# Latent attention: the softmax maxima from 64-row products, the two heads of a pair in two row groups of TensorE

## The chip, the cores and the metric

The kernel runs on one core of one Trainium2 chip, as one program of eight stages. The metric is device time in microseconds (us), the median of several executions. Before the change it is 3894.61 us, the median of 3 runs (3887.56 to 3901.64).

## The reference, cut to what matters

The program is a chain of eight residual blocks on x of 2 x 1024 tokens with 256 features. The change touches the first block alone, a cross attention whose queries are the 1024 normed tokens of a batch and whose keys and values are 77 context tokens and these same 1024 tokens (1101 keys), with 16 heads of 64:

```python
q = ln @ Wq                                     # ln: the normed x, 1024 tokens
kv_input = jnp.concatenate([xn, ln], axis=-2)   # xn: the normed context, 77 tokens
k, v = jnp.split(kv_input @ Wkv, 2, axis=-1)    # heads of 64
logits = jnp.einsum('bhld,bhsd->bhls', q * scale, k * scale)
w = softmax(logits)
out = jnp.einsum('bhls,bhsd->bhld', w, v)
x = x + out.reshape(B, L, 1024) @ Wo
```

The softmax is taken as exp(logit - m) / sum with a number m per query. Any m near the row's maximum gives the same quotient, so m need not be exact.

## The kernel before, in words

**Units.** `latent_attention` (line 201) works in 16 units; a unit is one pair of heads (hp, 8 of them) of one batch (b). Features of the pair's head j lie in the 64 partitions OWN[j], the other 64 are OTHER[j]. A unit n runs the attention of its own pair (`body`, line 407) and prepares the next unit m = n + 1: its query, key and value projections and its maxima. `units` (line 255) emits the prologue, which prepares unit 0, then the bodies; the middle ones are a hardware loop. The last body prepares nothing.

**Operands.** Products of queries and keys are taken of numbers split into a high and a low part, typed F32R. `q_one` holds q_hi in OWN[j] and a copy of it in OTHER[j]. `k_one` holds k_hi in OWN[j] and k_lo in OTHER[j]. So one product of 128 rows of the two gives q_hi k_hi + q_hi k_lo. `q_two` and `k_two` hold q_lo, k_hi, and in row AUX[j] the negated maximum against ones, which a second product adds.

**Maxima.** For each head j and each of 8 query tiles (qt) the 1101 keys are cut into 3 pieces of 367 (PIECE; 368 columns, PW, are computed). That makes 48 pieces per unit (PIECES). `maxima` on TensorE (line 345, product L355) writes piece i into bank MAX_BANKS[i % 3], which are banks 3, 6, 7. Piece 0 waits for k_second, pieces 1 and 2 for v_ready, and piece i from 3 on for the reduction of piece i - 3. VectorE (`prepare_k`, L564) reduces each piece to one column of `part_max`, then all to `nmax` (L567). TensorE transposes it (`rows`, L361), VectorE copies it (L570), and SP's queue sends it by DMA into q_two's rows for the next unit.

**A body on TensorE, in program order.** For each of 9 key tiles (kt) there are 4 halves (head j, 512 queries). A half is two score products of 512 columns, L432 (128 rows of k_one and q_one) and L434 (k_two, q_two), then `more()` twice. Each `more()` issues one piece of the next unit's maxima, from kt = 3 on; 6 x 4 halves of 2 pieces are the 48. After the halves of kt come the values of kt - 1 (L383, 8 products, 64 columns of weights each, two heads in two column groups). In kt 0 to 2 the projections (L309, L329, L332, L341) and the former unit's output product (L372) stand among the halves. After kt = 8 come `rows`, the last values and the denominators (L395).

**The other engines.** ScalarE takes each half's exponential (L514) and copies the projections out of PSUM (L479, L484, L489, L494). GpSimd sums the exponentials over key tiles (L621). VectorE splits (L541, L553, L558), copies (L547, L561), adds the output to x (L575), reduces the maxima, and normalises (L588). The order on every engine is the order written out in its function; semaphores join them, and SP's DMA queue only loads weights and sends the rows of maxima.

**A stage further on.** Stage F's attention (line 1661 on) has heads whose rows lie in 64 partitions. Its score products L1713 and maxima products L1667 are of 64 rows each, in pairs of two row groups, of F32R operands and 512 columns. L1653 and L1654 are products of 128 rows and 512 columns of such operands, L1659 and L1648 others of 128 rows.

Of the kernel before, what the change touches and what calls it, by code (L numbers as in the profile page):

```python
# [10 lines left out]
AX = mybir.AxisListType  # L11

P = 128
# [186 lines left out]
def latent_attention(nc, consts, x, a, ctx_n, w_qkv, w_o, t, zeros, slots_zeroed):  # L201
# [12 lines left out]
    PIECE = KEYS // 3  # L214
    PW = PIECE + 1
    KT = S // P + 1
    QT = S // P
    UNITS = 2 * QT
    RING = 3
    assert PIECE * 3 == KEYS and PIECE % 2  # L220
    OWN = [slice(0, DH), slice(DH, P)]
    OTHER = [slice(DH, P), slice(0, DH)]
    AUX = [DH, 0]
    MAX_BANKS = (3, 6, 7)
    DEN_BANKS = (3, 6)
    PIECES = 3 * UNITS
    with ExitStack() as stack:
        sc = Scope(nc, stack, "A")
        wqkv = sc.sb("wqkv", [P, 3, C, P])
# [1 line left out]
        q_one = sc.sb("q_one", [P, 2, 2, S], F32R)  # L231
        q_two = sc.sb("q_two", [P, 2, 2, S], F32R)
        k_one = sc.sb("k_one", [P, 2, 2, KEYS + 1], F32R)
# [4 lines left out]
        part_max = sc.sb("part_max", [P, UNITS, 3])  # L238
# [5 lines left out]
        ps = sc.psum()  # L244
# [3 lines left out]
        s = {n: sc.sem(n) for n in names.split()}  # L248
# [56 lines left out]
        def _(pe):  # L305
# [7 lines left out]
            def project_q(m, b):  # L313
                if b == 0:
                    pe.wait_ge(s["in_loaded"], 8 * m + 16)
                wait(pe, s["logden_ready"], 2 * m - 2)
                project(0, b).then_inc(s["q_ps"], 1)

            def project_k(m, b):
                if isinstance(m, int) and m < 2:  # L320
                    pe.wait_ge(s["q_lo"], 2 * m + 2)
                else:
                    pe.wait_ge(s["x_added"], 2 * m - 2)
                project(1, b).then_inc(s["k_ps"], 1)

            def project_ctx(m, b):

                for c in range(C):
                    pe.matmul(ps[:, 3, 0:CTX], wqkv[:, 1, c, :], ctx_n[:, c, b * CTX:(b + 1) * CTX],  # L329
                              start=c == 0, stop=c == C - 1)  # L330
                for c in range(C):
                    mm = pe.matmul(ps[0:CTX, 3, P:2 * P], ctx_n[:, c, b * CTX:(b + 1) * CTX], wqkv[:, 2, c, :],  # L332
                                   start=c == 0, stop=c == C - 1)
                mm.then_inc(s["ctx_ps"], 1)

            def project_v(m, b):

                pe.wait_ge(s["k_lo"], 2 * m + 2)
                for kt in range(KT - 1):
                    for c in range(C):  # L340
                        mm = pe.matmul(bank_pair(6)[:, kt * P:(kt + 1) * P], a[:, c, b * S + kt * P:b * S + (kt + 1) * P],  # L341
                                       wqkv[:, 2, c, :], start=c == 0, stop=c == C - 1)
                mm.then_inc(s["v_ps"], 1)

            def maxima(m, b, first, count):

                for i in range(first, min(first + count, PIECES)):
                    j, qt = divmod(i // 3, QT)
                    if i == 0:
                        pe.wait_ge(s["k_second"], 2 * m + 2)  # L350
                    elif i < 3:
                        pe.wait_ge(s["v_ready"], m + 1)
                    else:
                        pe.wait_ge(s["piece_max"], PIECES * m + i - 2)
                    pe.matmul(ps[:, MAX_BANKS[i % 3], 0:PW], q_one[:, b, j, qt * P:(qt + 1) * P],  # L355
                              k_one[:, b, j, (i % 3) * PIECE:(i % 3) * PIECE + PW], start=True, stop=True)\
                      .then_inc(s["piece_ps"], 1)

            def rows(m):
                pe.wait_ge(s["nmax_ready"], m + 1)  # L360
                pe.transpose(ps[0:UNITS, 7, 0:P], nmax[:, :], consts["ident"][:, :]).then_inc(s["rows_ps"], 1)  # L361
# [37 lines left out]
            def prologue(m, b):  # L399
                project_q(m, b)  # L400
                project_k(m, b)
                project_ctx(m, b)
                project_v(m, b)
                maxima(m, b, 0, PIECES)
                rows(m)

            def body(n, b, first, last):
                m, mb = n + 1, 1 - b
                if b == 1:
                    pe.wait_ge(s["out_loaded"], 8 * n + 8)  # L410
                pe.wait_ge(s["row_ready"], 32 * n + 32)
                pe.wait_ge(s["k_second"], 2 * n + 2)
                done = 0

                def more():

                    nonlocal done
                    if not last and kt >= 3 and done < PIECES:
                        maxima(m, mb, done, 1)
                        done += 1  # L420

                for kt in range(KT):
                    kw = P if kt < KT - 1 else CTX
                    for j in range(2):
                        for blk in range(2):
                            cols = slice(blk * BLK, (blk + 1) * BLK)
                            half = 4 * kt + 2 * j + blk
                            if half >= 3:
                                pe.wait_ge(s["exp_ready"], 4 * KT * n + half - 2)
                            else:  # L430
                                wait(pe, s["exp_ready"], 4 * KT * n)
                            pe.matmul(ps[0:kw, half % 3, :], k_one[:, b, j, kt * P:kt * P + kw], q_one[:, b, j, cols],  # L432
                                      start=True, stop=False)
                            pe.matmul(ps[0:kw, half % 3, :], k_two[:, b, j, kt * P:kt * P + kw], q_two[:, b, j, cols],  # L434
                                      start=False, stop=True).then_inc(s["score_ps"], 1)
                            more()
                            more()
                        if (kt, j) == (0, 0) and not last:
                            project_q(m, mb)
                        if kt == 1 and not first:  # L440
                            leave(n - 1, j, None if last else m)
                        if (kt, j) == (2, 0) and not last:
                            project_k(m, mb)
                            project_ctx(m, mb)
                        if j and kt:
                            values(n, b, kt - 1)
                        if (kt, j) == (2, 1) and not last:
                            project_v(m, mb)
                if not last:
                    kt = KT  # L450
                    while done < PIECES:
                        more()
                    rows(m)
                values(n, b, KT - 1)
                if last:
                    pe.wait_ge(s["x_added"], 2 * n)
                denominators(n)
                if last:
                    leave_last(n)
# [76 lines left out]
        def _(dve):  # L536
# [12 lines left out]
            def prepare_k(m, b):  # L549

                for j in range(2):
                    dve.wait_ge(s["k_hi"], 2 * m + j + 1)
                    dve.tensor_tensor(k_one[OTHER[j], b, j, 0:S], bank_pair(6)[OWN[j]], k_one[OWN[j], b, j, 0:S].bitcast(F32),  # L553
                                      ALU.subtract).then_inc(s["k_lo"], 1)
                dve.wait_ge(s["ctx_v"], m + 1)
                for j in range(2):
                    dve.wait_ge(s["ctx_hi"], 2 * m + j + 1)
                    dve.tensor_tensor(k_one[OTHER[j], b, j, S:KEYS], ps[OWN[j], 3, 0:CTX],  # L558
                                      k_one[OWN[j], b, j, S:KEYS].bitcast(F32), ALU.subtract).then_inc(s["ctx_lo"], 1)
                for j in range(2):  # L560
                    dve.tensor_copy(k_two[OWN[j], b, j, 0:KEYS], k_one[OWN[j], b, j, 0:KEYS].bitcast(F32)).then_inc(s["k_second"], 1)  # L561
                for i in range(PIECES):
                    dve.wait_ge(s["piece_ps"], PIECES * m + i + 1)
                    dve.tensor_reduce(part_max[:, i // 3, i % 3:i % 3 + 1], ps[:, MAX_BANKS[i % 3], 0:PIECE], AX.X,  # L564
                                      ALU.max).then_inc(s["piece_max"], 1)
                dve.wait_ge(s["piece_max"], PIECES * m + PIECES)
                dve.tensor_reduce(nmax[:, :], part_max[:, :, :], AX.X, ALU.max, negate=True).then_inc(s["nmax_ready"], 1)  # L567
                wait(dve, s["row_ready"], 32 * m)
                dve.wait_ge(s["rows_ps"], m + 1)
                dve.tensor_copy(nmax_rows[:, :], ps[0:UNITS, 7, 0:P]).then_inc(s["rows_ready"], 1)  # L570
# [2061 lines left out]
```

## Time and profile before

| what | value |
|---|---|
| median of 3 runs | 3894.61 us (3887.56 to 3901.64) |
| the profiled execution's own time | 3885.98 us |
| its span, first to last instruction | 3883.9 us |
| mean granted TensorE clock | 0.882 |
| PE (TensorE products) busy | 2982.6 us, 77% |
| PEld (its weight loads) busy | 1812.9 us, 47% |
| DVE (VectorE) busy | 2169.9 us, 56% |
| ACT (ScalarE) busy | 1530.2 us, 39% |
| POOL (GpSimd) busy | 1070.8 us, 28% |

All is from one profiled execution. PE's busy time counts a product from its start to its modelled end, so products that follow each other closely overlap in it; what one costs in a stream is read from start to start. Weight loads (PEld) run beside products.
### The profile page before, as it was taken

To read this page: it belongs to the slowest core of one execution; us is meant where nothing else is said; L and a number is where in the kernel's file an instruction comes from. 1 tells how busy PE (TensorE), PEld (TensorE's weight loads), DVE (VectorE), ACT (ScalarE), POOL (GpSimd) and SP (SyncE) were. 2 spreads that over 40 slices of the span, in tenths; PEclk is the share of its full clock that TensorE was granted. 3 is DMA by queue.
4 is the path that set the end of the run, shared out by engine and by line. 5 is a ranking of instruction groups with operands and counts; after the bars stand their busy time and mean duration, and the time that the engine had idled before them with its cause. 6 is when DMAs were issued, how large, how long until landed. Compare 5 with 4: busy or idle time off the path is not lost. (4 is left out here: it accounts for less than half of the span.)

```text
span 3883.9 us, 42386 instructions
## 1 busy us (share of the span) xinstructions
PE 2982.6 (77%) x14406; PEld 1812.9 (47%) x14406; DVE 2169.9 (56%) x4032; ACT 1530.2 (39%) x2131; POOL 1070.8 (28%) x628
## 2 busy tenths in 40 slices
PE   4899999999994668629968599999728971039989
PEld 1545454545442545329945243333228960014457
DVE  3646565555532437238827278888427846863366
ACT  2344444444441423416623335555605631012254
POOL 1356565656571313043303100000052311001100
PEclk7899999999996789759989779999958996569999
DMA  3020000000021410036510000000025631010150
GB/s 71 5 58 12 6 5 2 4 6 5 2 64 38 143 59 1 2 127 218 194 60 1 11 2 3 5 4 2 1 69 195 219 107 19 1 24 17 38 217 22
DMA packets 86631, 198.02 MB, mean 51 GB/s; under 512 B 19923, under 2 KB 62291, under 8 KB 78416
## 3 DMA queue, kind: packets, MB, share of 16 engines
q0 software_dynamic: 18480, 108.86, 7.8%
q1 hardware_dynamic: 64144, 83.24, 7.1%
q10 hardware_dynamic: 3856, 3.95, 0.5%
q8 instruction: 90, 1.47, 0.2%
q14 instruction: 61, 0.50, 0.0%
HBM read 145.99 MB, written 49.76 MB: 50 GB/s over the span
## 5 line engine op out<-in xcount | busy, mean ns | idle before, releaser
L621 POOL TENSOR_TENSOR A_key_sums<-A_key_sums,A_probs 128x1024 f32<-128x1024 f32 (+1 forms) x224 | 526.6, 2370 | 228.1 <-ACT A_probs L514 228.1
L514 ACT ACTIVATE A_probs<-A_banks 128x512 f32<-128x512 f32 (+1 forms) x576 | 329.1, 597 | 385.9 <-PE A_banks L434 383.7
L564 DVE TENSOR_REDUCE A_part_max<-A_banks 128x1 f32<-128x367 f32 x768 | 354.0, 531 | 157.1 <-PE A_banks L355 155.6
L1814 DVE TENSOR_REDUCE F_part_max<-F_banks 128x1 f32<-128x512 f32 x512 | 324.9, 683 | 58.6 <-PE F_banks L1667 55.7
L1760 ACT ACTIVATE F_probs<-F_banks 128x1024 f32<-128x1024 f32 x256 | 248.0, 1022 | 237.3 <-PE F_banks L1713 237.1
L383 PE MATMUL A_banks<-A_probs,A_v_tok 128*64 128x512 f32 x1152 | 278.7, 605 | 0.0
L432 PE MATMUL A_banks<-A_q_one,A_k_one 128*128 128x512 f32 (+1 forms) x576 | 256.4, 445 | 26.3 <-ACT A_probs L514 23.2
L355 PE MATMUL A_banks<-A_k_one,A_q_one 128*128 128x368 f32 x768 | 230.0, 382 | 6.8 <-ACT A_v_tok L494 6.4
L434 PE MATMUL A_banks<-A_q_two,A_k_two 128*128 128x512 f32 (+1 forms) x576 | 227.5, 395 | 0.0
L184 POOL TENSOR_SCALAR F_r<-F_r,F_ln_w 128x512 f32<-128x512 f32 x16 | 28.8, 1812 | 657.0 <-DVE F_r L149 657.0
L355 PEld LDWEIGHTS A_banks<-A_k_one,A_q_one 128*128 128x128 f32 x768 | 147.3, 192 | 94.9 <-DVE A_part_max L564 58.6
L2092 PE MATMUL G_banks<-G_path_rows,G_ctx_hi 77*128 77x512 f32 x8 | 5.2, 649 | 224.8 <-DMA G_path_rows<-align_path 224.8
L432 PEld LDWEIGHTS A_banks<-A_q_one,A_k_one 128*128 128x128 f32 (+1 forms) x576 | 106.3, 185 | 139.3 <-issue 97.5
L1667 PE MATMUL F_banks<-F_k_split,F_q_split 64*128 64x512 f32 x512 | 156.7, 489 | 7.0 <-DVE F_part_max L1814 5.2
L2253 POOL TENSOR_TENSOR H_diff<-H_logits 128x512 f32<-128x512 f32 x32 | 40.7, 1272 | 423.0 <-DVE H_logits L2229 417.4
L621 POOL TENSOR_TENSOR A_key_sums<-A_probs 128x1024 f32<-128x1024 f32 x32 | 75.9, 2374 | 262.1 <-ACT A_probs L514 262.1
L1680 PE MATMUL F_banks<-F_probs,F_v_tok 128*32 128x512 f32 x1024 | 143.2, 632 | 1.6 <-ACT F_probs L1760 1.5
L309 PE MATMUL A_banks<-g_y,A_wqkv 128*128 128x512 f32 x256 | 120.7, 616 | 30.6 <-DVE A_part_max L604 26.0
L879 PE MATMUL F_banks<-F_y_hi,F_w_split 128*128 128x256 f32 x736 | 129.4, 289 | 14.2 <-DVE F_w_split L1068 14.2
L879 PE MATMUL D_banks<-D_y_hi,D_w_split 128*128 128x256 f32 x736 | 128.9, 288 | 14.0 <-DVE D_w_split L1068 14.0
L1713 PE MATMUL F_banks<-F_q_split,F_k_split 64*128 64x512 f32 x512 | 131.0, 463 | 7.0 <-ACT F_probs L1760 5.8
L1667 PEld LDWEIGHTS F_banks<-F_k_split,F_q_split 64*128 64x128 f32 x512 | 71.8, 196 | 134.0 <-DVE F_part_max L1814 106.4
(567 smaller groups left out, 6542.3 us busy)
## 6 DMA issues: line engine op xcount, KB each, us to landing
Hm_staged<-in_H_w SPq DMA_DIRECT2D x6, 1024.0 KB, 5.2
moe_in_D<-A_zeros SPq DMA_DIRECT2D x1, 6003.0 KB, 27.0
moe_in_F<-A_zeros SPq DMA_DIRECT2D x1, 6003.0 KB, 26.1
D_tile_in<-moe_in_D SPq DMA_DIRECT2D x23, 261.0 KB, 5.8
F_tile_in<-moe_in_F SPq DMA_DIRECT2D x23, 261.0 KB, 5.2
H_phi<-in_H_w SPq DMA_DIRECT2D x5, 1024.0 KB, 5.4
H_w<-in_H_w SPq DMA_DIRECT2D x5, 1024.0 KB, 6.2
D_y_tok<-moe_out_D SPq DMA_DIRECT2D x8, 512.0 KB, 5.3
```

The source lines that it names most:

```text
L355: pe.matmul(ps[:, MAX_BANKS[i % 3], 0:PW], q_one[:, b, j, qt * P:(qt + 1) * P], k_one[:, b, j, (i % 3) * PIECE:(i % 3) * PIECE + PW], star ...
L383: mm = pe.matmul(ps[DH * j:DH * j + DH, 4 + blk, :], v_tok[:, b, kt, DH * j:DH * j + DH], probs[:, j, kt % RING, blk * BLK:(blk + 1) * BLK ...
L432: pe.matmul(ps[0:kw, half % 3, :], k_one[:, b, j, kt * P:kt * P + kw], q_one[:, b, j, cols], start=True, stop=False)
L434: pe.matmul(ps[0:kw, half % 3, :], k_two[:, b, j, kt * P:kt * P + kw], q_two[:, b, j, cols], start=False, stop=True).then_inc(s["score_ps" ...
L514: act.activation(probs[0:kw, j, kt % RING, blk * BLK:(blk + 1) * BLK], ps[0:kw, half % 3, :], ACT.Exp, scale=1.0 / 8.0).then_inc(s["exp_re ...
L564: dve.tensor_reduce(part_max[:, i // 3, i % 3:i % 3 + 1], ps[:, MAX_BANKS[i % 3], 0:PIECE], AX.X, ALU.max).then_inc(s["piece_max"], 1)
L621: pool.tensor_tensor(key_sums[0:kw, j, :], before, probs[0:kw, j, kt % RING, :], ALU.add).then_inc(s["summed"], 1)
L879: mm = pe.matmul(ps[:, 1 + pairs * (n % 2) + pair, at * SLOT:(at + 1) * SLOT], weight_in(i, w_part, pair, c, QM * q + at), part[:, i % 2, ...
L1667: mm = pe.matmul(bank, q_split[rr, b, qt * P // BLK, hd // 2, qt * P % BLK:qt * P % BLK + P], k_split[rr, b, hd // 2, kb * BLK:(kb + 1) * ...
L1680: mm = pe.matmul(ps[V0 * hd:V0 * hd + V0, 7, :], v_tok[:, b, kt, V0 * hd:V0 * hd + V0], probs[:, i % RING, hd, :], start=kt == 0, stop=kt ...
L1760: act.activation(probs[:, i % RING, heads_at, :], ps[:, heads_at, :], ACT.Exp, scale=DH ** -0.5).then_inc(s["exp_ready"], 1)
L1814: op = dve.tensor_reduce(part_max[:, maximum_at(hd, qt), kb:kb + 1], bank, AX.X, ALU.max)
```

## The change

TensorE forms the maxima from q_hi k_hi alone: the product takes the 64 rows OWN[j] of `q_one` and `k_one`, not all 128, so the term q_hi k_lo is left out of the maxima (the scores keep it). Pieces are reordered: 24 pairs (PAIRS), a pair being the same query tile and third of the keys for head 0 and head 1, whose 64 rows lie in the two halves of the array's rows. A pair goes into banks MAX_BANKS[(2 pair) % 3] and MAX_BANKS[(2 pair + 1) % 3]. It waits once: the first pair for ctx_lo and v_ready, every other for piece_max of 2 pair - 1 pieces, that is, until the first member of the pair before is reduced. `more()` stands once in each half instead of twice and issues a pair. VectorE reduces as many pieces as before, in the new order, into other columns of `part_max`.

```diff
--- before.py
+++ after.py
@@ -223,7 +223,8 @@
     AUX = [DH, 0]
     MAX_BANKS = (3, 6, 7)
     DEN_BANKS = (3, 6)
-    PIECES = 3 * UNITS
+    PAIRS = 3 * QT
+    PIECES = 2 * PAIRS
     with ExitStack() as stack:
         sc = Scope(nc, stack, "A")
         wqkv = sc.sb("wqkv", [P, 3, C, P])
@@ -344,17 +345,17 @@
 
             def maxima(m, b, first, count):
 
-                for i in range(first, min(first + count, PIECES)):
-                    j, qt = divmod(i // 3, QT)
-                    if i == 0:
-                        pe.wait_ge(s["k_second"], 2 * m + 2)
-                    elif i < 3:
+                for pair in range(first, min(first + count, PAIRS)):
+                    qt, third = divmod(pair, 3)
+                    if pair == 0:
+                        pe.wait_ge(s["ctx_lo"], 2 * m + 2)
                         pe.wait_ge(s["v_ready"], m + 1)
                     else:
-                        pe.wait_ge(s["piece_max"], PIECES * m + i - 2)
-                    pe.matmul(ps[:, MAX_BANKS[i % 3], 0:PW], q_one[:, b, j, qt * P:(qt + 1) * P],
-                              k_one[:, b, j, (i % 3) * PIECE:(i % 3) * PIECE + PW], start=True, stop=True)\
-                      .then_inc(s["piece_ps"], 1)
+                        pe.wait_ge(s["piece_max"], PIECES * m + 2 * pair - 1)
+                    for j in range(2):
+                        pe.matmul(ps[:, MAX_BANKS[(2 * pair + j) % 3], 0:PW], q_one[OWN[j], b, j, qt * P:(qt + 1) * P],
+                                  k_one[OWN[j], b, j, third * PIECE:third * PIECE + PW], start=True, stop=True)\
+                          .then_inc(s["piece_ps"], 1)
 
             def rows(m):
                 pe.wait_ge(s["nmax_ready"], m + 1)
@@ -401,7 +402,7 @@
                 project_k(m, b)
                 project_ctx(m, b)
                 project_v(m, b)
-                maxima(m, b, 0, PIECES)
+                maxima(m, b, 0, PAIRS)
                 rows(m)
 
             def body(n, b, first, last):
@@ -415,7 +416,7 @@
                 def more():
 
                     nonlocal done
-                    if not last and kt >= 3 and done < PIECES:
+                    if not last and kt >= 3 and done < PAIRS:
                         maxima(m, mb, done, 1)
                         done += 1
 
@@ -434,7 +435,6 @@
                             pe.matmul(ps[0:kw, half % 3, :], k_two[:, b, j, kt * P:kt * P + kw], q_two[:, b, j, cols],
                                       start=False, stop=True).then_inc(s["score_ps"], 1)
                             more()
-                            more()
                         if (kt, j) == (0, 0) and not last:
                             project_q(m, mb)
                         if kt == 1 and not first:
@@ -448,7 +448,7 @@
                             project_v(m, mb)
                 if not last:
                     kt = KT
-                    while done < PIECES:
+                    while done < PAIRS:
                         more()
                     rows(m)
                 values(n, b, KT - 1)
@@ -561,7 +561,9 @@
                     dve.tensor_copy(k_two[OWN[j], b, j, 0:KEYS], k_one[OWN[j], b, j, 0:KEYS].bitcast(F32)).then_inc(s["k_second"], 1)
                 for i in range(PIECES):
                     dve.wait_ge(s["piece_ps"], PIECES * m + i + 1)
-                    dve.tensor_reduce(part_max[:, i // 3, i % 3:i % 3 + 1], ps[:, MAX_BANKS[i % 3], 0:PIECE], AX.X,
+                    qt, third = divmod(i // 2, 3)
+                    of = i % 2 * QT + qt
+                    dve.tensor_reduce(part_max[:, of, third:third + 1], ps[:, MAX_BANKS[i % 3], 0:PIECE], AX.X,
                                       ALU.max).then_inc(s["piece_max"], 1)
                 dve.wait_ge(s["piece_max"], PIECES * m + PIECES)
                 dve.tensor_reduce(nmax[:, :], part_max[:, :, :], AX.X, ALU.max, negate=True).then_inc(s["nmax_ready"], 1)
```

## Rows read from the trace of the kernel before

**Rows 1.** Windows (us; busy PE, PEld, DVE, ACT, POOL; clock; DMA share, GB/s)

```profile
216.00:1162.00 946.00, 910.67 (x3837) 487.97 (x3836) 512.06 (x882) 447.93 (x715) 559.46 (x238) 1.00 0.06 17
2300.00:2750.00 450.00, 415.36 (x2198) 169.59 (x2196) 368.55 (x618) 243.30 (x253) 0.00 (x0) 0.97 0.01 3
...
530.86:596.05 65.19, 62.90 (x267) 33.92 (x265) 36.62 (x63) 30.93 (x49) 37.66 (x16) 1.00 0.03 8
...
125.00:130.00 5.00, 5.00 (x13) 3.25 (x12) 5.00 (x12) 0.00 (x0) 0.00 (x0) 0.50 0.00 0
```

**Rows 2.** Page, costliest groups: the maxima products

```profile
L355 PE MATMUL A_banks<-A_k_one,A_q_one 128*128 128x368 f32 x768 | 230.0, 382 | 6.8 <-ACT A_v_tok L494 6.4
```

**Rows 3.** Timeline (start us, us, engine, line), TensorE, key step kt = 4

```profile
504.94 0.50 PE L432 MATMUL A_banks<-A_q_one,A_k_one 128*128 128x512 f32 x1
505.27 0.39 PE L434 MATMUL A_banks<-A_q_two,A_k_two 128*128 128x512 f32 x1
505.50 0.49 PE L355 MATMUL A_banks<-A_k_one,A_q_one 128*128 128x368 f32 x2
505.83 0.40 PE L432 MATMUL A_banks<-A_q_one,A_k_one 128*128 128x512 f32 x1
506.07 0.40 PE L434 MATMUL A_banks<-A_q_two,A_k_two 128*128 128x512 f32 x1
506.30 0.59 PE L355 MATMUL A_banks<-A_k_one,A_q_one 128*128 128x368 f32 x2
506.73 0.39 PE L432 MATMUL A_banks<-A_q_one,A_k_one 128*128 128x512 f32 x1
...
508.61 1.94 PE L383 MATMUL A_banks<-A_probs,A_v_tok 128*64 128x512 f32 x8
```

**Rows 4.** Timeline, VectorE in the same key step

```profile
505.86 3.66 DVE L564 TENSOR_REDUCE A_part_max<-A_banks 128x1 f32<-128x367 f32 x8 [1.88 <-PE A_banks L355]
```

**Rows 5.** Timeline, TensorE, stage F: pairs of 64 rows between products of 128 rows

```profile
2352.57 0.50 PE L1667 MATMUL F_banks<-F_k_split,F_q_split 64*128 64x512 f32 x2
2353.01 0.50 PE L1653 MATMUL F_banks<-F_qk_hi,F_place_hi_lo 128*128 128x512 f32 x1
2353.34 0.40 PE L1654 MATMUL F_banks<-F_qk_lo,F_place_hi_lo 128*128 128x512 f32 x1
...
2354.20 0.39 PE L1654 MATMUL F_banks<-F_qk_lo,F_place_hi_lo 128*128 128x512 f32 x1
2354.52 0.50 PE L1713 MATMUL F_banks<-F_q_split,F_k_split 64*128 64x512 f32 x2
2354.85 0.39 PE L1667 MATMUL F_banks<-F_k_split,F_q_split 64*128 64x512 f32 x1
```

**Rows 6.** Timeline, weight loads: of the maxima, and after a change of form

```profile
505.27 0.42 PEld L355 LDWEIGHTS A_banks<-A_k_one,A_q_one 128*128 128x128 f32 x2
...
2354.52 0.19 PEld L1713 LDWEIGHTS F_banks<-F_q_split,F_k_split 64*128 64x128 f32 x2 [0.36 <-issue]
```

**Rows 7.** Timeline, prologue: maxima products, reductions, the load that waits

```profile
116.62 0.77 PE L355 MATMUL A_banks<-A_k_one,A_q_one 128*128 128x368 f32 x3 [0.94 <-ACT A_v_tok L494]
117.09 2.33 DVE L564 TENSOR_REDUCE A_part_max<-A_banks 128x1 f32<-128x367 f32 x5 [0.84 <-PE A_banks L355]
117.69 0.19 PEld L355 LDWEIGHTS A_banks<-A_k_one,A_q_one 128*128 128x128 f32 x1 [0.60 <-DVE A_part_max L564]
```

**Rows 8.** Timeline, kt = 3: the product that waits for v_tok, and the values

```profile
559.73 0.44 PE L355 MATMUL A_banks<-A_k_one,A_q_one 128*128 128x368 f32 x1 [0.35 <-ACT A_v_tok L494]
...
562.69 0.65 PE L383 MATMUL A_banks<-A_probs,A_v_tok 128*64 128x512 f32 x2
```

**Rows 9.** Timeline, prologue at the lower clock: four maxima products

```profile
126.64 1.99 PE L355 MATMUL A_banks<-A_k_one,A_q_one 128*128 128x368 f32 x4
```

**Rows 10.** Timeline, end of a unit: the negated maxima, and their transpose

```profile
526.16 0.20 DVE L567 TENSOR_REDUCE A_nmax<-A_part_max 128x16 f32<-128x48 f32 x1
...
527.07 0.28 PE L361 MATMUL A_banks<-g_ident,A_nmax 128*16 128x128 f32 x1
```

## The prediction, made before the changed kernel ran

> **What bounds the kernel now.** I first read the busy time by stretches of the span [rows 1]. Latent attention's main stretch lasts 946 us; TensorE is busy for 911 of them at a granted clock of 1.00, VectorE for 512, ScalarE for 448. One unit in it (two heads of one batch) takes 65.19 us and TensorE is busy for 62.90. So TensorE's stream sets the time of this stage, and what a unit gains or loses there comes through whole, 15 times (unit 16 prepares no successor), beside one prologue. The costliest groups [rows 2] say what the edit touches: 768 maxima products (L355), each reduced once by VectorE (L564).
>
> Next the order of TensorE's work in one step of the key loop (kt = 4, from 504.94 to 508.61) [rows 3]. Four halves follow each other, each of two score products (L432, L434) and two maxima products, then the values (L383, eight products in 1.94 us). A 512-column score product takes 0.23 to 0.24 us from start to start (505.83, 506.07, 506.30), a 368-column maxima product 0.165 (two in 505.50 to 505.83). By these a half would be 0.24 + 0.23 + 0.33 = 0.80 us. It is 0.90 (505.83 to 506.73), because VectorE drains the pieces one each 0.45 us: eight reductions in 3.66 us, each 0.53 long, is (3.66 - 0.53) / 7 = 0.447 [rows 4]. Two of them are 0.89. Inside this burst VectorE sets the pace, with three banks in flight; in the values that follow it catches up. So a shorter TensorE product alone can't make a half shorter than 0.89, and any longer cycle lengthens the unit.
>
> **The change part by part.** Counts stay: 24 pairs per unit, one in each of the 24 halves of kt = 3 to 8, 768 products, 768 reductions with the same operand. ScalarE, GpSimd and all DMAs keep their work. The new index of part_max costs nothing: the same 48 numbers are written, one per reduction. Two things change: the form of the product (64 rows instead of 128), and the wait.
>
> *The form.* Stage F already runs pairs of 64-row products between 128-row ones, of the same operand kind, so its rows price the pair [rows 5].
> - Both members run at once: two products of L1713 have 0.50 us together. The slot of one product, 0.165 us, goes away per pair.
> - Entering: L1654 (128 rows) to L1713 (64 rows) is 2354.20 to 2354.52, 0.32 us, against 0.23 from L434 to L355 now. +0.09.
> - The pair itself takes 0.33 to the next start in the same form (2354.52 to 2354.85), not 0.23, and leaving it takes 0.43 (2352.57 to 2353.01), so +0.10 for leaving. Its 512 columns are 368 here, 0.07 less by the rows above: 0.36 us from the pair's start to the next L432.
> - The first 128-row product after it takes 0.33 (2353.01 to 2353.34) instead of 0.24. The same 0.33 stands after the 64-column values (504.94 to 505.27) [rows 3].
>
> The reason of these 0.10 us shows in the weight loads [rows 6]: inside one form the load of L355 begins at 505.27, 0.23 us ahead of its product; after a change of form the load of L1713 begins at 2354.52 with its product. So TensorE's own path of a half becomes 0.33 + 0.32 + 0.36 = 1.01 us, against 0.80 of its own and 0.90 in fact.
>
> The rows thus show a late load besides a drain. The Trainium skill, TensorE: Matmul & The Clock Gate, section "Step-by-step: what each phase is for", says that weight loads are pulled ahead of running matmuls if their row groups differ or if they go to the background buffer. The trace agrees within one form (0.23 us ahead) and not across a change of form (0 us ahead). By that rule in all places TensorE's path would be 0.24 + 0.32 + 0.26 = 0.82 us instead of 1.01. I take 1.01, since it is measured at exactly such a border.
>
> *The wait.* Before, piece i waited for reduction i - 3, each member for itself, so two undrained pieces covered the round trip. Now a pair 2p, 2p+1 waits once, until piece 2p - 2, the first member of the pair before, is reduced. That is a closed loop: pair starts, its first reduction starts, that ends, the next pair's load starts. The prologue shows both legs with nothing queued [rows 7]: product at 116.62, reduction at 117.09 (0.47); the load that waits for it at 117.69 (0.60). Sum 1.07 us. Meanwhile VectorE reduces the second member (0.45), so it is not in the loop. 1.07 is above the 1.01 of TensorE's path, so the loop decides, by 0.06 us. Behind the waiting pair stand the next score products and behind those ScalarE's exponentials, which have slack here.
>
> *Sum of a key step.* First half 0.33 + 0.32 to the first pair, which needn't wait since VectorE caught up; three loops of 1.07; 0.36 from the last pair to the values: 4.22 us, where it was 508.61 - 504.94 = 3.67. +0.55. For kt = 3 the first pair starts where piece 1 now starts, at 559.73, as it too waits for ScalarE's copy of the values' tile; from there to the values it was 2.96 us [rows 8] and becomes 3 x 1.07 + 0.36 = 3.57, +0.61. The wait on ctx_lo instead of k_second is hidden by this later wait. A unit: 5 x 0.55 + 0.61 = 3.36 us; 15 units: 50 us.
>
> *Prologue.* No scores stand between the pairs, so no change of form, only the loop. Now a pair's worth is 0.89. Some 5 pairs run at full clock (+0.18 each). Then the granted clock is 0.50 [rows 1], 1.2 GHz, where a product has 0.65 us (four in 1.99, 0.45 apart [rows 9]) against 0.43 at 2.4 GHz (0.77 for the three at 116.62, the last two 0.17 apart [rows 7]), so the loop is 1.07 + 0.22 = 1.29 for some 18 pairs (+0.40 each): 0.9 + 7.2 = 8 us.
>
> *Hidden.* At a unit's end the negated maximum is ready at 526.16 + 0.20 and TensorE takes it at 527.07 [rows 10], 0.7 us later; with the later last reduction (pair start + 0.92 + 0.53 + 0.25 = 1.70 against 0.36 and nearly all of the values' 1.94) some 0.5 us of this is left. Gone, it would cost what is missing there, once per unit.
>
> *Total.* 50 + 8 = 58 us. The profiled execution took 3886.0 us (span 3883.9), so it would take 3944; the median of the runs is 8.6 above it, 3894.6, so my number is 3952.
>
> *Bounds.* Low: the loop takes less than TensorE's 1.01. A step is 4 x 1.01 = 4.04, +0.37, over 90 steps 33 us, with 4 in the prologue: 3932. Below nothing needs a half under 0.90, which only a rival gives. High: the wait and the border add up rather than overlap (after the load is released, another 0.09 to empty the array): loop 1.16, step 4.49, +0.82, 74 us, and 10: 3979.
>
> **The rivals.**
> *Members one after the other.* The change wouldn't do what it says: both heads' products would stream in turn. TensorE's path is 1.01 + 0.17 = 1.18, a step 0.65 + 3 x 1.18 + 0.53 = 4.72, +1.05, 95 us and 8: 3998. Against it: two products in 0.50 us [rows 5]. For it: a wait stands ahead of each pair here. Chance 0.06.
>
> *The border is free.* Then a step is 0.33 + 0.23 + 3 x 1.07 + 0.36 = 4.13, +0.46, 41 and 8 us: 3944. Still slower, since the loop decides. The Trainium skill, same page, section "Measured speedup vs the span model", makes a packed group last one matmul and some 4 ns per tile; the trace agrees on the start of the two, but its rows charge the borders too [rows 5]. Chance 0.07.
>
> *Faster: VectorE's pace decides.* In the 24 halves of a unit the border is free and the round trip of the wait is shorter than two reductions, 0.89 us, the point from which this decides. A step is then 0.33 + 0.23 + 3 x 0.89 + 0.26 = 3.49, -0.18, over 90 steps -16 us: 3879. For it: VectorE does run at 0.447 back to back [rows 4], and a slot of 0.165 is saved. Against: the legs of 0.47 and 0.60 [rows 7] and the border rows. Chance 0.05.
>
> *About the same.* Border free and a round trip near 0.95: 0.56 + 2.85 + 0.26 = 3.67, no change per step and some 2 us in the prologue: 3897. Same evidence against. Chance 0.05. A fallen clock is in neither: stage F, with such pairs, runs at 0.97 over 450 us [rows 1].
>
> **How the numbers follow.** My forecast has 0.77, its own span 3932 to 3979; with the free border inside it that is 0.84, less some 0.04 for tails. To hold 8 in 10 I give 3925 to 3982. What a measurement of this kernel can tell from no change is about 0.3%, 12 us (the three runs lie within 14). Faster 0.05, same 0.05, slower 0.90.
>
> **What would show it.** Right: L355 with 64 rows, its pairs with starts a few ns apart; L434 to pair 0.32, pair to L432 0.36, L432 to L434 0.33; next pair about 1.07 after the last; VectorE's reductions no longer back to back in a burst but in twos; a unit near 68.5 us; the prologue's maxima some 8 us longer; all other stages as before. Wrong: a half of 0.90 or less (no loop), members 0.16 apart, loads ahead of products at the border, or a unit at 65 us or below.

## The result, and the profile after

The changed kernel takes 3949.35 us (median of 4 runs, 3943.45 to 3950.67), against 3891.09 us for the kernel before over the same comparison (4 runs). The ratio is 1.0146, 95% interval [1.0123, 1.0168]: 58 us slower. The forecast was 3952 us, 58 slower than the 3894.61 known when it was made; a fourth run of the kernel before has moved its median by 3.5 us.

The profiled execution of the changed kernel took 3949.97 us, its span 3947.9. Line numbers have moved by one or two: the maxima products are L356, their reductions L566, the score products L433 and L435, the values L384.

The page, costliest groups, products and weight loads (PEld) of the maxima:

```profile
L356 PE MATMUL A_banks<-A_k_one,A_q_one 64*128 64x368 f32 x768 | 171.4, 443 | 25.9 <-DVE A_part_max L566 14.4
...
L356 PEld LDWEIGHTS A_banks<-A_k_one,A_q_one 64*128 64x128 f32 x768 | 73.6, 188 | 180.6 <-DVE A_part_max L566 134.9
```

The products are now of 64 rows (`64*128 64x368`), and a pair is counted once where its members overlap: 171.4 us busy for the same 768, where it was 230.0 [rows 2]. Read as busy time this looks like 59 us gained. But the loads waited 134.9 us for VectorE.

One unit, as a window:

```profile
626.44:694.89 68.45, 65.84 (x267) 29.31 (x265) 38.15 (x63) 30.92 (x49) 37.59 (x16) 1.00 0.00 0
```

68.45 us from one unit's first score product to the next one's, where it was 65.19 [rows 1]. The unit is longer by 3.26 us; 15 of them make 49 us.

TensorE's timeline of a key step shows where they come from:

```profile
522.24 0.50 PE L433 MATMUL A_banks<-A_q_one,A_k_one 128*128 128x512 f32 x1
522.58 0.40 PE L435 MATMUL A_banks<-A_q_two,A_k_two 128*128 128x512 f32 x1
522.90 0.43 PE L356 MATMUL A_banks<-A_k_one,A_q_one 64*128 64x368 f32 x2
523.26 0.50 PE L433 MATMUL A_banks<-A_q_one,A_k_one 128*128 128x512 f32 x1
523.60 0.40 PE L435 MATMUL A_banks<-A_q_two,A_k_two 128*128 128x512 f32 x1
523.96 0.43 PE L356 MATMUL A_banks<-A_k_one,A_q_one 64*128 64x368 f32 x2
...
526.46 1.94 PE L384 MATMUL A_banks<-A_probs,A_v_tok 128*64 128x512 f32 x8
```

Against the step before [rows 3], with 0.23 to 0.24, 0.23 and 0.33 us (0.43 where VectorE holds the second piece back) for the three parts of a half: the pair's two products start within 0.01 us (0.43 us for both; a single one has 0.43 in experiment 4). L433 to L435 is 0.34 in every half, not only in the first. From the pair to the next L433 it is 0.36. From the first pair to the second (522.90 to 523.96) it is 1.06 us, and 0.36 of these 1.06 are between L435 and the pair. The four halves take 526.46 - 522.24 = 4.22 us, where they took 3.67.

The weight loads in the same step, and then VectorE's reductions:

```profile
522.34 0.19 PEld L435 LDWEIGHTS A_banks<-A_q_two,A_k_two 128*128 128x128 f32 x1
522.90 0.19 PEld L356 LDWEIGHTS A_banks<-A_k_one,A_q_one 64*128 64x128 f32 x2 [0.37 <-issue]
523.26 0.19 PEld L433 LDWEIGHTS A_banks<-A_q_one,A_k_one 128*128 128x128 f32 x1 [0.17 <-issue]
...
523.96 0.18 PEld L356 LDWEIGHTS A_banks<-A_k_one,A_q_one 64*128 64x128 f32 x2 [0.40 <-DVE A_part_max L566]
```

```profile
523.37 4.18 DVE L566 TENSOR_REDUCE A_part_max<-A_banks 128x1 f32<-128x367 f32 x8 [1.91 <-PE A_banks L356]
```

L435's load starts while L433's product runs. The pair's load starts with its product, at 522.90, and the next one, at 523.96, ends a wait for a reduction. Eight reductions take 4.18 us here, 3.66 before [rows 4]: VectorE no longer sets the pace, it waits too.

In the prologue, at a granted clock of 1.00 and later of 0.50:

```profile
116.25 0.43 PE L356 MATMUL A_banks<-A_k_one,A_q_one 64*128 64x368 f32 x2 [0.62 <-DVE A_part_max L566]
...
117.31 0.44 PE L356 MATMUL A_banks<-A_k_one,A_q_one 64*128 64x368 f32 x2 [0.63 <-DVE A_part_max L566]
```

```profile
126.19 0.68 PE L356 MATMUL A_banks<-A_k_one,A_q_one 64*128 64x368 f32 x2 [0.63 <-DVE A_part_max L566]
...
127.50 0.68 PE L356 MATMUL A_banks<-A_k_one,A_q_one 64*128 64x368 f32 x2 [0.62 <-DVE A_part_max L566]
```

Pair to pair is 1.06 us at the upper level and 1.31 at the lower one, where two pieces took 0.89. The whole prologue is best read from the first product that waits for ScalarE's copy of the values (116.62 before [rows 7]) to the transpose of the negated maxima; the kernel before, then the changed one:

```profile
138.46 0.38 PE L361 MATMUL A_banks<-g_ident,A_nmax 128*16 128x128 f32 x1 [0.90 <-DVE A_nmax L567]
```

```profile
114.16 0.44 PE L356 MATMUL A_banks<-A_k_one,A_q_one 64*128 64x368 f32 x2 [1.20 <-ACT A_v_tok L494]
...
145.08 0.38 PE L362 MATMUL A_banks<-g_ident,A_nmax 128*16 128x128 f32 x1 [1.31 <-DVE A_nmax L569]
```

138.46 - 116.62 = 21.8 us have become 145.08 - 114.16 = 30.9: +9.1 us. With 49 us of the bodies this makes the 58.

### The profile page after: what moved, and what is told of

Its sections match the earlier page's. It is cut to its first block and busy times, and to the rows that moved or that the text cites. A ratio compares the mean times of both kernels' runs of the same rounds, so it can differ in the third digit from the quotient of the medians.

```text
span 3947.9 us, 42126 instructions
## 1 busy us (share of the span) xinstructions
PE 3026.8 (77%) x14406; PEld 1742.5 (44%) x14406; DVE 2196.2 (56%) x4032; ACT 1530.7 (39%) x2131; POOL 1067.7 (27%) x628
## 5 line engine op out<-in xcount | busy, mean ns | idle before, releaser
L566 DVE TENSOR_REDUCE A_part_max<-A_banks 128x1 f32<-128x367 f32 x768 | 379.0, 535 | 192.9 <-PE A_banks L356 172.2
L433 PE MATMUL A_banks<-A_q_one,A_k_one 128*128 128x512 f32 (+1 forms) x576 | 283.9, 493 | 26.2 <-ACT A_probs L514 23.1
L384 PE MATMUL A_banks<-A_probs,A_v_tok 128*64 128x512 f32 x1152 | 278.7, 605 | 0.0
L435 PE MATMUL A_banks<-A_q_two,A_k_two 128*128 128x512 f32 (+1 forms) x576 | 228.8, 397 | 0.0
L356 PE MATMUL A_banks<-A_k_one,A_q_one 64*128 64x368 f32 x768 | 171.4, 443 | 25.9 <-DVE A_part_max L566 14.4
L433 PEld LDWEIGHTS A_banks<-A_q_one,A_k_one 128*128 128x128 f32 (+1 forms) x576 | 105.9, 184 | 187.4 <-issue 144.3
L356 PEld LDWEIGHTS A_banks<-A_k_one,A_q_one 64*128 64x128 f32 x768 | 73.6, 188 | 180.6 <-DVE A_part_max L566 134.9
```

The source lines that it names most:

```text
L356: pe.matmul(ps[:, MAX_BANKS[(2 * pair + j) % 3], 0:PW], q_one[OWN[j], b, j, qt * P:(qt + 1) * P], k_one[OWN[j], b, j, third * PIECE:third ...
L384: mm = pe.matmul(ps[DH * j:DH * j + DH, 4 + blk, :], v_tok[:, b, kt, DH * j:DH * j + DH], probs[:, j, kt % RING, blk * BLK:(blk + 1) * BLK ...
L566: dve.tensor_reduce(part_max[:, of, third:third + 1], ps[:, MAX_BANKS[i % 3], 0:PIECE], AX.X, ALU.max).then_inc(s["piece_max"], 1)
```

## Experiments

All ratios are against runs of the kernel before on the same chip. "Step" is one key step of kt 4 to 7, "pair to pair" the distance of the second, third and fourth pair's start in it from the one before.

**1. The wait alone.** Products of 128 rows in the old order and banks; only the wait is the changed kernel's.

```diff
                     elif i < 3:
                         pe.wait_ge(s["v_ready"], m + 1)
+                        if i == 2:
+                            pe.wait_ge(s["piece_max"], PIECES * m + 1)
                     else:
-                        pe.wait_ge(s["piece_max"], PIECES * m + i - 2)
+                        pe.wait_ge(s["piece_max"], PIECES * m + i - 2 + (1 - i % 2))
```

> The kernel before with the change's wait alone: every even piece waits until piece i - 2 is reduced, products stay at 128 rows. Theory (the loop product, reduction, next load sets the half, 1.06 us in the trace of the changed kernel, whatever the form of the product): pair to pair 1.06 us, a key step 0.33 + 0.23 + 3 x 1.06 + 0.52 = 4.26 instead of 3.67, some +53 us in the bodies and +7 in the prologue: about 3950, a unit near 68.7 us. Rival (the change of form costs the time, the wait is hidden behind it): with no change of form there is nothing to pay, 3891 to 3900.

3942.56 us against 3888.77, ratio 1.0143 [1.0124, 1.0162]: +54 us. TensorE in a step (the maxima products are L357, the scores L434 and L436):

```profile
521.30 0.50 PE L357 MATMUL A_banks<-A_k_one,A_q_one 128*128 128x368 f32 x2
521.64 0.39 PE L434 MATMUL A_banks<-A_q_one,A_k_one 128*128 128x512 f32 x1
521.87 0.39 PE L436 MATMUL A_banks<-A_q_two,A_k_two 128*128 128x512 f32 x1
522.26 0.60 PE L357 MATMUL A_banks<-A_k_one,A_q_one 128*128 128x368 f32 x2
...
523.33 0.60 PE L357 MATMUL A_banks<-A_k_one,A_q_one 128*128 128x368 f32 x2
...
524.39 0.60 PE L357 MATMUL A_banks<-A_k_one,A_q_one 128*128 128x368 f32 x2
```

No form changes between 521.30 and 524.39, and still the pairs stand 1.07 us apart; only the first distance is shorter (0.96), because the first pair's load was early. That, 0.1 us in each of 90 steps, is most of what the run lacks to the expected 3950. TensorE has 0.39 from L436 to the pair instead of 0.23. So the wait alone makes almost the whole loss. The rival, by which nothing is to be paid without a change of form, falls.

**2. The form alone.** The changed kernel with the old waits, each member for its own bank.

```diff
-                    else:
-                        pe.wait_ge(s["piece_max"], PIECES * m + 2 * pair - 1)
                     for j in range(2):
+                        if pair and (pair > 1 or j):
+                            pe.wait_ge(s["piece_max"], PIECES * m + 2 * pair + j - 2)
```

> The changed kernel with the old waits: pairs of 64 rows, but each member waits for its own bank (piece i - 3). Theory (TensorE's own path of a half, 0.33 + 0.32 + 0.36 = 1.01, stands just under the loop): pair to pair 1.01 to 1.02 us, a key step 4.04 to 4.08, +33 to +37 us in the bodies, prologue as before: 3924 to 3928. Rival (the wait is all of the cost): 3891. Rival (the form is all of it): 3949, as the changed kernel.

3937.05 us, ratio 1.0123 [1.0106, 1.0141]: +48 us, some ten more than expected.

```profile
515.84 0.43 PE L356 MATMUL A_banks<-A_k_one,A_q_one 64*128 64x368 f32 x2
...
516.87 0.46 PE L356 MATMUL A_banks<-A_k_one,A_q_one 64*128 64x368 f32 x2
...
517.91 0.46 PE L356 MATMUL A_banks<-A_k_one,A_q_one 64*128 64x368 f32 x2
```

Pair to pair is 1.03 and 1.04, not 1.01. The pair of 516.87 lasts 0.46 us where the one of 515.84 lasts 0.43: its second member starts late. I had called this kernel free of the loop, which it isn't. Member 1 of a pair waits for the reduction of piece 2p - 2, the very one for which the changed kernel's pair waits; only member 0 is let go early. Its start is bound to 1.06 us after the former pair's, and the next L433 goes behind it. So neither edit can be undone alone with much effect: two parts that cost 54 and 48 us alone cost 58 together. Of the 10 us that the old waits give back, most is prologue, where no border stands: read as above, from 116.33 to 138.55, it takes 22.2 us instead of 30.9.

**3 and 4. Half the maxima, in either form.** To price the change of form with no wait near, head 1's maxima are left out (its rows of the negated maximum then come from the zeros of `part_max`): one product per half, of 128 rows in one kernel, of the 64 rows OWN[0] in the other.

```diff
-    PIECES = 3 * UNITS
+    PIECES = 3 * QT
...
-                            more()
                             more()
```

The second has in addition:

```diff
-                    pe.matmul(ps[:, MAX_BANKS[i % 3], 0:PW], q_one[:, b, j, qt * P:(qt + 1) * P],
-                              k_one[:, b, j, (i % 3) * PIECE:(i % 3) * PIECE + PW], start=True, stop=True)\
+                    pe.matmul(ps[:, MAX_BANKS[i % 3], 0:PW], q_one[OWN[j], b, j, qt * P:(qt + 1) * P],
+                              k_one[OWN[j], b, j, (i % 3) * PIECE:(i % 3) * PIECE + PW], start=True, stop=True)\
```

> Leaves out the maxima of head 1 (24 pieces per unit, one per half, products of 128 rows). A measure of a half without VectorE's limit and without a change of form: 0.235 + 0.235 + 0.165 = 0.64 us. A key step 2.7 instead of 3.67, -85 us in the bodies and -11 in the prologue: about 3795.

> Leaves out the maxima of head 1 as the kernel beside it, and takes the products of head 0 from 64 rows. No wait is near (three banks for single pieces), so the difference to the 128-row one is the price of the change of form alone. Theory: a half of 0.33 + 0.32 + 0.36 = 1.01 us, 0.37 more, over 360 halves +130 us: about 3920 to 3927. Rival (the border is cheap in this stage, and only the wait cost time): no more than 10 us over the 128-row one.

3804.78 us (ratio 0.9776 [0.976, 0.9792]) and 3909.34 us (1.0044 [1.0027, 1.0061]). TensorE's maxima products of 128 rows, a half apart, and then a half with 64 rows:

```profile
520.49 0.33 PE L355 MATMUL A_banks<-A_k_one,A_q_one 128*128 128x368 f32 x1
...
521.12 0.34 PE L355 MATMUL A_banks<-A_k_one,A_q_one 128*128 128x368 f32 x1
```

```profile
502.66 0.43 PE L355 MATMUL A_banks<-A_k_one,A_q_one 64*128 64x368 f32 x1
503.02 0.50 PE L432 MATMUL A_banks<-A_q_one,A_k_one 128*128 128x512 f32 x1
503.36 0.40 PE L434 MATMUL A_banks<-A_q_two,A_k_two 128*128 128x512 f32 x1
503.68 0.43 PE L355 MATMUL A_banks<-A_k_one,A_q_one 64*128 64x368 f32 x1
```

A half is 0.63 to 0.65 us in one form and 1.02 in the other, with no wait in the rows: 0.17 of product, against 0.32 into the pair's place, 0.36 out of it, and 0.34 for the L432 behind it. The same number of products in the other form costs 105 us. I had expected 125 to 132. Two things were left out: in the last half of a step the border to the values stands in both kernels, so that a step's halves grow from 2.75 to 4.11 us, by 1.36 and not by four times 0.38, which makes 122 us in 90 steps; and the 128-row kernel has become so quick there that other engines hold it up (its denominators wait 8.5 us for GpSimd's sums over 13 units, a wait that the kernel before doesn't show). Some 7 us of the difference stay unassigned.

**5. The changed kernel with short reductions.** Each reduction reads 183 of its 367 columns, so half of every piece is left out of the maxima. That shortens the reductions, and with them the loop; no product changes.

```diff
-                    dve.tensor_reduce(part_max[:, of, third:third + 1], ps[:, MAX_BANKS[i % 3], 0:PIECE], AX.X,
+                    dve.tensor_reduce(part_max[:, of, third:third + 1], ps[:, MAX_BANKS[i % 3], 0:PIECE // 2], AX.X,
```

> The changed kernel with each reduction over 183 of the 367 columns (leaves out half of every piece from the maxima; products stay as they are). A reduction gets some 0.19 us shorter, so the loop falls from 1.06 to about 0.87, below TensorE's own path. Theory (the later of loop and path decides): pair to pair 1.02, the path, and not less; a key step 0.66 + 3 x 1.016 + 0.36 = 4.07 instead of 4.21, -13 us in the bodies, -5 in the prologue: about 3931. Rival (the loop alone costs the time, the border is hidden in it): the whole loss returns, 3870 to 3891.

**6. The wait alone with short reductions.** Experiment 1 with the same edit of the reduction.

> The kernel with the change's wait alone (128 rows), with the same short reductions (leaves out half of every piece from the maxima). No border and a loop of 0.87 against TensorE's path of 0.80 for the half. Theory: pair to pair 0.87, close to the 0.89 of the kernel before; about 3885. With the kernel beside it this prices the border: same work, same waits, 45 us apart. Rival (a border costs nothing once the wait is short): both the same.

3934.94 us (ratio 1.0107 [1.009, 1.0124]) and 3887.7 us (0.9994 [0.9985, 1.0004]). Pairs in the first and in the second:

```profile
514.25 0.43 PE L356 MATMUL A_banks<-A_k_one,A_q_one 64*128 64x368 f32 x2
...
515.27 0.43 PE L356 MATMUL A_banks<-A_k_one,A_q_one 64*128 64x368 f32 x2
...
516.30 0.43 PE L356 MATMUL A_banks<-A_k_one,A_q_one 64*128 64x368 f32 x2
```

```profile
511.85 0.56 PE L357 MATMUL A_banks<-A_k_one,A_q_one 128*128 128x368 f32 x2
...
512.72 0.57 PE L357 MATMUL A_banks<-A_k_one,A_q_one 128*128 128x368 f32 x2
...
513.60 0.58 PE L357 MATMUL A_banks<-A_k_one,A_q_one 128*128 128x368 f32 x2
```

Pair to pair 1.02 to 1.03 with borders, 0.87 to 0.88 without. The loop is equally short in both; 47 us stay for the borders, and the wait alone costs nothing once its loop is under the half. A half takes the later of the two.

**7. Borders twice.** Products of 64 rows, one after each of the two score products, with the old wait for each bank. (The first edit of `maxima` goes back to single pieces, as in the kernel before; the index of heads and tiles stays as changed.)

```diff
                             pe.matmul(ps[0:kw, half % 3, :], k_one[:, b, j, kt * P:kt * P + kw], q_one[:, b, j, cols],
                                       start=True, stop=False)
+                            more()
                             pe.matmul(ps[0:kw, half % 3, :], k_two[:, b, j, kt * P:kt * P + kw], q_two[:, b, j, cols],
                                       start=False, stop=True).then_inc(s["score_ps"], 1)
                             more()
```

> The changed kernel's products of 64 rows, but one after each of the two score products of a half, each with the old wait for its own bank: four changes of form per half instead of two, and no concurrency. Theory (a visit of 64-row form costs the next products 0.09 + 0.10 + 0.09 + 0.10): a half of 2 x (0.33 + 0.09 + 0.36) = 1.56 us, a key step 6.3 instead of 4.2, +185 us in the bodies, -8 in the prologue: about 4125. Rival (the cost hangs on the wait, not on the number of changes): evenly spaced pieces wait less, so 3870 to 3900, as the 128-row kernel with pieces apart.

4286.81 us, ratio 1.1032 [1.0998, 1.1065]: +397 us, where I had expected +235. The half is as foretold:

```profile
640.37 0.43 PE L357 MATMUL A_banks<-A_k_one,A_q_one 64*128 64x368 f32 x1
640.74 0.50 PE L437 MATMUL A_banks<-A_q_two,A_k_two 128*128 128x512 f32 x1
641.17 0.43 PE L357 MATMUL A_banks<-A_k_one,A_q_one 64*128 64x368 f32 x1
...
641.95 0.43 PE L357 MATMUL A_banks<-A_k_one,A_q_one 64*128 64x368 f32 x1
```

640.37 to 641.95 is 1.58 us for two products of 368 and two of 512 columns, each with a border on both sides. What was missing stands in the window over this stage:

```profile
216.00:1500.00 1284.00, 1255.73 (x3689) 537.20 (x3688) 561.48 (x875) 432.43 (x683) 522.38 (x223) 0.85 0.03 8
```

The granted clock is 0.85 there, not 1.00. The same two score products and two pieces in a stretch at the lower level, and its window:

```profile
633.57 0.67 PE L357 MATMUL A_banks<-A_k_one,A_q_one 64*128 64x368 f32 x1
...
636.22 0.67 PE L357 MATMUL A_banks<-A_k_one,A_q_one 64*128 64x368 f32 x1
```

```profile
633.57:636.22 2.65, 2.65 (x5) 1.14 (x4) 1.08 (x2) 0.60 (x1) 1.23 (x1) 0.50 0.00 0
```

2.65 us at 0.50, where it is 1.58 at 1.00. What this makes of the missing time is worked out in the last section.

**8. Pieces apart, 128 rows.** TensorE's own path of a half is 0.80 us, which the kernel before doesn't reach with its pieces in twos. So the kernel before, with one piece after each score product:

```diff
                             pe.matmul(ps[0:kw, half % 3, :], k_one[:, b, j, kt * P:kt * P + kw], q_one[:, b, j, cols],
                                       start=True, stop=False)
+                            more()
                             pe.matmul(ps[0:kw, half % 3, :], k_two[:, b, j, kt * P:kt * P + kw], q_two[:, b, j, cols],
                                       start=False, stop=True).then_inc(s["score_ps"], 1)
                             more()
-                            more()
```

> The kernel before, its pieces moved apart: one after each of the two score products of a half, where both stood after the second. Theory (in a burst VectorE's 0.447 per piece holds TensorE back by some 0.1 us in three halves of four, because two pieces at once ask for a bank early): evenly spaced pieces ask later, the waits shrink from 0.24 to about 0.1 us per key step, -12 us: about 3879. Rival (VectorE's pace of 0.89 per half binds however the pieces are placed): 3891.

3868.67 us, ratio 0.9953 [0.9936, 0.9969]: 20 us faster than the kernel before, some 80 faster than the changed one.

```profile
503.11 0.50 PE L432 MATMUL A_banks<-A_q_one,A_k_one 128*128 128x512 f32 x1
503.44 0.33 PE L355 MATMUL A_banks<-A_k_one,A_q_one 128*128 128x368 f32 x1
503.61 0.39 PE L435 MATMUL A_banks<-A_q_two,A_k_two 128*128 128x512 f32 x1
503.84 0.33 PE L355 MATMUL A_banks<-A_k_one,A_q_one 128*128 128x368 f32 x1
504.00 0.39 PE L432 MATMUL A_banks<-A_q_one,A_k_one 128*128 128x512 f32 x1
...
506.56 1.94 PE L383 MATMUL A_banks<-A_probs,A_v_tok 128*64 128x512 f32 x8
```

Each product of 368 columns has its slot of 0.17 and each of 512 its 0.23. The four halves take 506.56 - 503.11 = 3.45 us, where it was 3.67; times 90 steps this is the 20 us, where I had expected 12. Only the last pieces of a step wait, by 0.03 to 0.07 us.

VectorE's burst and the load of the step's last piece, here and then before:

```profile
503.81 3.66 DVE L564 TENSOR_REDUCE A_part_max<-A_banks 128x1 f32<-128x367 f32 x8 [1.65 <-PE A_banks L355]
506.19 0.19 PEld L355 LDWEIGHTS A_banks<-A_k_one,A_q_one 128*128 128x128 f32 x1
```

```profile
508.24 0.19 PEld L355 LDWEIGHTS A_banks<-A_k_one,A_q_one 128*128 128x128 f32 x1 [0.19 <-DVE A_part_max L564]
```

VectorE is no quicker: eight reductions take 3.66 us as before [rows 4], and the last load starts 2.38 us after the first of them in both (503.81 to 506.19, 505.86 to 508.24). What is new is that the burst starts 0.70 us into the step instead of 0.92 (503.11 to 503.81, 504.94 to 505.86), as its first piece no longer stands behind the second score product. These 0.22 us are the whole gain; that spaced pieces ask later for their banks, the reason that I had given, is not what makes it.

**9. One piece behind the values.** As 8, and in kt 3 to 7 the eighth piece goes behind the values.

```diff
-                            more()
+                            if (j, blk) != (1, 1) or kt == KT - 1:
+                                more()
...
                             values(n, b, kt - 1)
+                            if kt < KT - 1:
+                                more()
```

> As the kernel with pieces apart, and in kt = 3 to 7 the eighth piece goes behind the values. Theory: seven pieces in the burst, the eighth where VectorE has caught up; a key step's halves come down to TensorE's own 0.80 each: -0.24 us per step, up to -20 us: 3871 to 3880. Rival (VectorE isn't what holds the burst): 3891.

3871.35 us, ratio 0.9959 [0.9945, 0.9972]. It is no better than 8, whose interval overlaps it: whatever was left to save in the burst, the piece behind the values gave no net gain.

## Why the prediction came out as it did

**Which engine sets a half.** Right for pieces in twos: VectorE's 0.447 per piece did. That no half can be shorter than 0.89 us is too strong: with the pieces apart (experiment 8) the halves take 0.79 to 0.83 at the same pace of VectorE, since three banks cover the difference over four halves. What binds is the whole burst, from its first reduction on.

**Members run at once.** Right: 0.43 us for two. The rival of members in turn (3998) is out. The Trainium skill, TensorE: Matmul & The Clock Gate, section "Measured speedup vs the span model", gives a packed group one matmul's time and some 4 ns for each further tile. The trace agrees on the group itself, two starts within 0.01 us; the time around the group is another matter, as the next point shows.

**The price of the border.** 0.32 in, 0.36 out, 0.33 for the first product behind were read from stage F; 0.32, 0.36 and 0.34 stand in the trace after, and the path of 1.01 is 1.02 to 1.03 in experiments 4 and 5. The weight load comes late at every border, as in stage F: the pair's at 522.90 starts with its product. The Trainium skill, TensorEngine Tiling (Array Packing), section "Key Properties", says that a change of tiling mode, not merely of the tile, drains TensorE. The trace agrees that there is such a gap: 0.32 us from L435 to the pair against 0.23 inside one form. I put these 0.09 down to the drain. The rows show a second half, of the same size: the load that is no longer hidden, seen as a single product of 0.43 us (experiment 4) against 0.33 (experiment 8).

**The loop.** 1.07 was the forecast, 1.06 is measured, and experiment 1 shows it without any border. The upper bound, where the wait and the border add up to a loop of 1.16, is out: they overlap. The rival "border free" (3944) is out by the rows of the border and by the 105 and 47 us that borders cost without the wait (experiments 3 to 6), not by the time: the wait alone gives 3943, nearly the same number. From the changed kernel's time alone nobody could have told them apart.

**The sums.** A step 4.22 as forecast. A unit +3.26 against +3.36, 49 us against 50. The prologue +9.1 against +8: the clock fell after three distances at 1.06 us, not five, so twenty have 1.31, and the first piece no longer runs ahead of the copy of the values. A unit's end kept 0.55 us of slack (negated maxima ready at 622.10, taken at 622.65), where 0.5 was forecast. That these misses of 1 us cancel, and 58 meets 58, is luck: the runs of the kernel before alone spread over 16 us. The lower bound was sized too low: it had 33 + 4 = 37 us for a loop shorter than the path, and experiment 5 measures 45. Its units of 67.63 us (from one transpose L362 to the next) make 37 of them, its prologue 4, since there a loop at the lower clock stays above 0.89; the other 4 are of the size of its runs' spread (3927.98 to 3936.47) and not assigned.

**What I missed** was in the expectations behind the prediction. I took the old waits for free of the loop (experiment 2): the forecast had spoken of "two undrained pieces" that cover the round trip, which holds for products issued singly, not for a pair whose second member has the next score product behind it. And the forecast said that a fallen clock was in none of its cases. For this kernel it hardly mattered; in experiment 7, with twice the borders, it did.

**The rivals on the other side.** "Faster" needed a round trip under 0.89 us and a free border. Experiment 6 has a loop of 0.87 and no border, though with four products in a half and shorter reductions, and ends at the time of the kernel before; neither condition holds in the changed kernel. "About the same" needed a free border too, and a round trip near 0.95 where 1.06 is measured.

## What to carry to other kernels

Before a product is made smaller, look at what sets its slot: here TensorE already waited for the engine that drains it, and the nearer gain lay in moving the same products apart (20 us). Count borders, not rows: a visit of one pair of 64-row products between full ones saves one slot of 0.17 us and costs two drains and two late loads, 0.38 us in these rows. By these numbers a visit would need three pairs to pay; that is an estimate, and no run tried one. And where one wait guards buffers that are refilled together, draw the loop of product, drain and release; when such a loop and another cost lie over each other, undoing either one alone gives back little (5 and 10 us of 58 here), so undo both before naming the cause.

## What the runs showed of the hardware that was not expected

The granted clock fell in experiment 7, in a stage in which TensorE is counted as busy for 1256 of 1284 us: 0.85 in the mean, where the kernel before holds 1.00 [rows 1]. With the two levels 1.00 and 0.50, some 0.30 of the stage, 385 us, ran at 1.2 GHz. What the engine did just before nearly every fall was one product, one border, one product.

A half took 1.58 us at the upper level and 2.65 at the lower, so 385 us lose 385 x (1 - 1.58 / 2.65) = 155 us, an estimate from this run's own rows. The borders account for some 235 of the 397 us, and the 162 that are left are close to it. So the time is explained by borders and clock; that the borders are what made the clock fall is not shown, as no run has so many borders without the falls.

The changed kernel, with half as many borders, shows in its profiled execution two units of 70.04 and 69.83 us instead of 68.45, each with one fall, and the kernel before shows one such unit. Before both falls of the changed kernel the engine ran scores and the former unit's output product (L373), no maxima, so nothing in the rows lays these two to its borders.
